# Attention scores from split queries and keys in three f32r passes, with another table of turns and another end

### What is the reference?

```python
x = source                              # (32, 256, 128)
xn = layernorm(x)
q, k, v = (einsum('bld,hdk->bhlk', xn, W) + b for W, b in ((Wq, bq), (Wk, bk), (Wv, bv)))
scores = einsum('bhqd,bhkd->bhqk', q, k) / 8 + triu(-inf, 1)
attn = softmax(scores, axis=2)          # over the queries
att = (attn @ v).heads_joined @ Wc + bc
# FFN on xn: top 2 of 8 experts by softmax(xn @ gate_w.T) + gate_b, and a shared expert
h = swiglu((xn @ w1[e].T + b1[e]) * (xn @ w3[e].T + b3[e]))
ffn = sum over the token's 2 experts of weight * (h @ w2[e].T + b2[e]) + shared(xn)
out = x + att + ffn
```

### What does the change do?

The tile qk becomes two f32r tiles. ScalarE writes the rounded part as it did, and VectorE then subtracts it from the bank and writes the rest, in two operations a turn behind the four parts of its masking; the semaphore qk_lo takes the place of qk_ready where TensorE waits. Each score product is three passes: high by high, low key by high query, high key by low query. The group, expert-weight and routing turns are moved, and the second experts' biases share the room of a tile of the statistics. At the end the last sequence but one is no longer added in DRAM by GpSimd: its sum is read back and added on VectorE, as for the last; and the last routed tiles get their bias ahead of the masks of a turn and are added one turn earlier.

```diff
 def seq_added_at(k, end):
 
-    if k == DS * (end - 1) + 2:
-        return end - 2
     return k // DS - 2 if k % DS == 0 and 0 <= k // DS - 2 < end - 2 else None
+
+
+def duo_added_at(k, end):
+
+    u = Duo(k - 3 if k >= DS * (END_R - 1) + 4 else k - 4, end)
+    return u if u.routed else None
 
 
 def order_of_adds(end):
 
     of_tile, of_seq, n = {}, {}, 0
     for k in range(DS * end + 3):
-        if Duo(k - 4, end).routed:
-            for i in range(2):
-                of_tile[Duo(k - 4, end).r, i] = n
-                n += 1
         b = seq_added_at(k, end)
         if b is not None:
             of_seq[b] = n
             n += 1
+        u = duo_added_at(k, end)
+        if u is not None:
+            for i in range(2):
+                of_tile[u.r, i] = n
+                n += 1
     return of_tile, of_seq, n
...
-        b2_all = sb("b2_all", [P, E * P])
...
+        b2_all = xs[:, 0].rearrange("p t d -> p (t d)")
...
-        last_sum = sb("last_sum", [P, KT, P])
+        last_sum = sb("last_sum", [P, 2, KT, P])
         yout = [sb(f"yout{par}", [P, KT, P]) for par in range(2)]
 
-        qk = sb("qk", [P, 2, 2, L])
+        qk = [sb(f"qk{part}", [P, 2, 2, L], F32R) for part in range(2)]
...
-        group_turns = (0, 1, 2, 3, 5, 6, 7, 9, 10, 11, 14, 15, 17, 18, 19)
-        w13_turns = (4, 8, 12, 16, 20, 22, 23, 24)
-        w2_turns = (26, 27)
-        max_at, softmax_at, first_at, second_at = (9, 21), (10, 22), (11, 23), (12, 24)
-        count_at, place_at, place_first_at, place_second_at = (13, 25), (13, 25), (14, 26), (15, 27)
+        last_but_one = sem("last_but_one")
+
+        group_turns = (0, 1, 2, 4, 5, 6, 8, 9, 10, 14, 16, 17, 18, 20, 21)
+        w13_turns = (3, 6, 7, 15, 19, 22, 23, 27)
+        w2_turns = (11, 24)
+        max_at, softmax_at, first_at, second_at = (9, 22), (10, 23), (11, 24), (12, 25)
+        count_at, place_at, place_first_at, place_second_at = (13, 26), (13, 26), (14, 27), (15, 28)
...
+                    sp.wait_ge(stats_done, GROUPS // 2)
                     sp.dma_start(b2_all[:, :], b2.rearrange("e (a d) -> a (e d)", a=1).to_broadcast([P, E * P])).then_inc(bias_in, 16)
...
             sp.wait_ge(added, 16 * adds)
-            sp.dma_start(last_sum[:, :, :], sum_dram[END_R * L:TOKENS].rearrange("(t p) d -> p t d", p=P)).then_inc(last_in, 16)
-            copy_out(TOKENS // HALVES, END_R * L)
-            sp.wait_ge(y_ready, B)
-            sp.dma_start(out_rows[END_R * L:TOKENS].rearrange("(t p) d -> p t d", p=P), yout[(B - 1) % 2][:, :, :]).then_inc(out_stored, 16)
-            sp.wait_ge(out_stored, 48)
+            sp.dma_start(last_sum[:, :, :, :].rearrange("p s t d -> p (s t) d"),
+                         sum_dram[(B - 2) * L:TOKENS].rearrange("(n p) d -> p n d", p=P)).then_inc(last_in, 16)
+            copy_out(TOKENS // HALVES, (B - 2) * L)
+            for b, done in ((B - 2, last_but_one), (B - 1, y_ready)):
+                sp.wait_ge(done, B if b == B - 1 else 1)
+                sp.dma_start(out_rows[b * L:(b + 1) * L].rearrange("(t p) d -> p t d", p=P), yout[b % 2][:, :, :]).then_inc(out_stored, 16)
+            sp.wait_ge(out_stored, 64)
...
+                if seq_added_at(k, B) is not None and k >= DS * END_R:
+                    add_seq(seq_added_at(k, B))
                 for i in range(2):
                     if duo(k + 2).routed:
                         gather(duo(k + 2), i)
                     if i == 1:
                         scatter_slots(1, k, 0, min(1, scatters_at(1, k)))
-                    if duo(k - 4).routed:
-                        add_tile(duo(k - 4), i)
+                    if duo_added_at(k, B):
+                        add_tile(duo_added_at(k, B), i)
                 scatter_slots(1, k, 1, scatters_at(1, k))
-                if seq_added_at(k, B) is not None:
+                if seq_added_at(k, B) is not None and k < DS * END_R:
                     add_seq(seq_added_at(k, B))
                 scatter_slots(0, k, 0, scatters_at(0, k))
...
-                act.activation(qk[:, x, :, :].rearrange("p j l -> p (j l)"), bank[:, :], ACT.Copy).then_inc(qk_ready, 1)
+                act.activation(qk[0][:, x, :, :].rearrange("p j l -> p (j l)"), bank[:, :], ACT.Copy).then_inc(qk_ready, 1)
...
-                        pe.wait_ge(qk_ready, 2 * k - 1)
+                        pe.wait_ge(qk_lo, 2 * k - 1)
...
-                def first_keys(x, hh):
+                def first_keys(x, hh, n):
                     rows = slice(DK * hh, DK * (hh + 1))
-                    return pe.matmul(p_s[hh][:, x * L:(x + 1) * L], qk[rows, x, 1, 0:P], qk[rows, x, 0, :],
-                                     start=True, stop=True, skip_group_check=True)
-
-                def second_keys(x, hh):
+                    return pe.matmul(p_s[hh][:, x * L:(x + 1) * L], qk[n == 1][rows, x, 1, 0:P], qk[n == 2][rows, x, 0, :],
+                                     start=(n == 0), stop=(n == 2), skip_group_check=True)
+
+                def second_keys(x, hh, n):
                     rows = slice(DK * hh, DK * (hh + 1))
-                    return pe.matmul(p_sk[:, (2 * hh + x) * P:(2 * hh + x + 1) * P], qk[rows, x, 1, P:L], qk[rows, x, 0, P:L],
-                                     start=True, stop=True, skip_group_check=True)
-
-                pe.wait_ge(qk_ready, 2 * k + 2)
+                    return pe.matmul(p_sk[:, (2 * hh + x) * P:(2 * hh + x + 1) * P], qk[n == 1][rows, x, 1, P:L], qk[n == 2][rows, x, 0, P:L],
+                                     start=(n == 0), stop=(n == 2), skip_group_check=True)
+
+                pe.wait_ge(qk_lo, 2 * k + 2)
                 if k >= 1:
                     pe.wait_ge(masked, 4 * k)
-                first_keys(0, 0)
-                second_keys(0, 1)
-                second_keys(1, 1).then_inc(scores_second, 1)
-                first_keys(1, 0).then_inc(scores_first[0], 1)
-                first_keys(0, 1)
+                first_keys(0, 0, 0)
+                second_keys(0, 1, 0)
+                second_keys(0, 1, 1)
+                first_keys(0, 0, 1)
+                second_keys(0, 1, 2)
+                second_keys(1, 1, 0)
+                first_keys(0, 0, 2)
+                second_keys(1, 1, 1)
+                second_keys(1, 1, 2).then_inc(scores_second, 1)
+                for n in range(3):
+                    ins = first_keys(1, 0, n)
+                    if n == 2:
+                        ins.then_inc(scores_first[0], 1)
+                    first_keys(0, 1, n)
                 pe.wait_ge(scores_second, 2 * k + 1)
-                second_keys(0, 0)
-                first_keys(1, 1).then_inc(scores_first[1], 1)
-                second_keys(1, 0).then_inc(scores_second, 1)
+                second_keys(0, 0, 0)
+                first_keys(1, 1, 0)
+                second_keys(0, 0, 1)
+                second_keys(0, 0, 2)
+                first_keys(1, 1, 1)
+                second_keys(1, 0, 0)
+                second_keys(1, 0, 1)
+                first_keys(1, 1, 2).then_inc(scores_first[1], 1)
+                second_keys(1, 0, 2).then_inc(scores_second, 1)
...
-                    pe.wait_ge(qk_ready, 2 * (k + 1) + 2)
+                    pe.wait_ge(qk_lo, 2 * (k + 1) + 2)
...
-                    pe.wait_ge(qk_ready, 2 * (k + 1) + 1)
+                    pe.wait_ge(qk_lo, 2 * (k + 1) + 1)
...
+            def split_qk(k, x):
+                if k >= LAST:
+                    return
+                dve.wait_ge(qk_ready, 2 * k + x + 1)
+                dve.tensor_tensor(qk[1][:, x, :, :].rearrange("p j l -> p (j l)"), (p_qk, p_v)[x][:, :],
+                                  qk[0][:, x, :, :].rearrange("p j l -> p (j l)").bitcast(F32), ALU.subtract).then_inc(qk_lo, 1)
...
                 if b == B - 1:
                     dve.wait_ge(last_based, 1)
-                    base = last_sum[:, :, :]
+                    base = last_sum[:, 1]
                 dve.tensor_tensor(yout[b % 2][:, :, :], p_acc[:, 0:L].rearrange("p (t d) -> p t d", t=KT), base, ALU.add).then_inc(y_ready, 1)
 
-            def base_of_last():
+            def sum_last():
                 dve.wait_ge(last_in, 16)
-                dve.tensor_tensor(last_sum[:, :, :], last_sum[:, :, :], out_bias[:, 2, :].unsqueeze(1).to_broadcast([P, KT, P]),
+                dve.wait_ge(y_ready, B - 1)
+                dve.tensor_tensor(yout[B % 2][:, :, :], yout[B % 2][:, :, :], last_sum[:, 0], ALU.add).then_inc(last_but_one, 1)
+                dve.tensor_tensor(last_sum[:, 1], last_sum[:, 1], out_bias[:, 2, :].unsqueeze(1).to_broadcast([P, KT, P]),
                                   ALU.add).then_inc(last_based, 1)
 
             def dstep(k):
                 u = duo(k)
+                if duo(k - 3).routed and k >= DS * END_R:
+                    add_bias(duo(k - 3))
                 mask_and_max(k, 0)
-                if group_at(k - 1) is not None:
-                    split_xnT(group_at(k - 1))
                 if u.there:
```

(11 more changed lines are left out.)

### Where does the old version spend its time?

One profiled execution on the slowest core, in us unless ns is written; L12 is line 12 of the kernel. 1 busy time (PEld: TensorE's weight loads), 2 busy tenths in 40 slices (PEclk: granted clock), 3 DMA queues, 4 the chain that ended last, 5 costly groups with the idle time before them and its releaser, 6 DMA issues.

```text
span 1142.2 us, 29597 instructions
## 1 busy us (share of the span) xinstructions
PE 1084.7 (95%) x9116; PEld 943.5 (83%) x9116; DVE 775.0 (68%) x3498; ACT 866.3 (76%) x3118; POOL 590.2 (52%) x560
## 2 busy tenths in 40 slices
PE   6889979998999999999999999999999999999994
PEld 4778868877888888888888888888888888888883
DVE  5765666578677676776776776766767767767762
ACT  2676756677778878878888788788788887887883
POOL 2312217875546776667675555554554455554522
PEclk9999989999999999999999999999999999999997
DMA  9575313311112222222222222422212222222213
GB/s 242 176 224 158 107 47 99 107 25 28 26 22 38 39 39 36 35 27 41 36 37 39 43 29 43 110 40 39 41 24 36 39 41 36 41 29 32 38 18 92
DMA packets 91630, 68.53 MB, mean 60 GB/s; under 512 B 17811, under 2 KB 85037, under 8 KB 91350
## 3 DMA queue, kind: packets, MB, share of 16 engines
q0 software_dynamic: 37936, 23.24, 16.4%
q1 hardware_dynamic: 45222, 39.21, 11.4%
q10 hardware_dynamic: 8320, 4.19, 1.4%
HBM read 39.97 MB, written 34.88 MB: 66 GB/s over the span
## 4 chain that ended last, share of the span: by engine, by line
PE 78%; DVE 7%; ACT 7%; issue 3%; DMA 3%; SPq 1%; DVEq 0%; POOL 0%; ACTq 0%; POOLq 0%
PE p_o L922 13%; PE p_acc L936 8%; PE p_sa L867 7%; PE p_h L758 6%; ACT probs L664 5%; PE p_v L758 4%; PE p_v L760 4%; PE p_v L759 4%; PE p_h L760 4%; PE p_h L759 4%; PE p_sk L872 4%; PE p_qk L993 3%; PE p_sb L867 2%; PE p_qk L758 2%; PE p_qk L759 2%
## 5 line engine op out<-in xcount | busy, mean ns | idle before, releaser
L664 ACT ACTIVATE probs<-masked_s,neg_max 128x256 f32<-128x256 f32 (+1 forms) x1024 | 450.9, 447 | 4.7 <-DVE neg_max L1228 4.5
L566 POOL DMA_INDIRECT sum_dram<-yu,slots x144 | 230.1, 1598 | 243.6 <-DMA sum_dram<-yu,slots 115.4
L1257 DVE TENSOR_TENSOR hgl<-p_h,h 128x256 f32<-128x256 f32 x208 | 88.1, 424 | 203.6 <-ACT h L684 200.9
L553 POOL DMA_INDIRECT xu<-xn_dram,slots x144 | 146.7, 1018 | 114.9 <-PE p_o L978 73.8
L684 ACT ACTIVATE h<-p_h 128x256 f32<-128x256 f32 x208 | 77.9, 375 | 165.3 <-PE p_h L760 165.3
L664 ACT ACTIVATION_READ_ACCUMULATOR probs<-masked_s,neg_max 128x1 f32 x1024 | 197.7, 193 | 0.0
L922 PE MATMUL p_o<-probs,vs 128*64 128x256 f32 (+1 forms) x2048 | 194.7, 332 | 2.6 <-ACT aT L696 1.8
L922 PEld LDWEIGHTS p_o<-probs,vs 128*64 128x64 f32 x2048 | 127.2, 136 | 56.2 <-issue 3.4
L872 PE MATMUL p_sk<-qk 64*128 64x128 f32 x1024 | 168.5, 285 | 0.0
L542 POOL DMA_INDIRECT slots_dram<-pairs,slot_row x128 | 126.7, 989 | 60.6 <-issue 37.2
L872 PEld LDWEIGHTS p_sk<-qk 64*128 64x128 f32 x1024 | 142.4, 187 | 5.0
(11 more groups left out here) (195 smaller groups left out, 2703.4 us busy)
## 6 DMA issues: line engine op xcount, KB each, us to landing
xnT_dram<-xnT SPq DMA_DIRECT2D x32, 256.0 KB, 2.6
xT<-xnT_dram SPq DMA_DIRECT2D x30, 256.0 KB
xg<-in_L_attn_source SPq DMA_DIRECT2D x16, 256.0 KB, 3.2
xs<-in_L_attn_source ACTq DMA_DIRECT2D x8, 512.0 KB, 6.2
xn_dram<-xg SPq DMA_DIRECT2D x16, 256.0 KB, 3.5
sum_dram<-yout POOLq DMA_DIRECT2D x31, 128.0 KB
xu<-xn_dram,slots POOLq DMA_INDIRECT x144
sum_dram<-yu,slots POOLq DMA_INDIRECT x144
```

Of the source, the lines that this page charges most:

```text
L553: pool.indirect_dma_start(out=xu[:, u.r % 2, i, :], out_offset=None, in_=xn_dram[:, :], in_offset=bass.IndirectOffsetOnAxis(ap=slots[:, t, ...
L566: pool.indirect_dma_start(out=sum_dram[:, :], out_offset=bass.IndirectOffsetOnAxis(ap=slots[:, 2 * u.r + i, 0:1].bitcast(U32), axis=0), in ...
L664: ins = act.activation(probs[:, k % 2, x, hh, cols], masked_s[:, x, hh, cols], ACT.Exp, bias=neg_max[:, x, hh, kt:kt + 1], scale=-1.0, acc ...
```

### How fast was the old version?

| What | Value |
|---|---|
| time, median of 3 runs | 1144.99 us (1143.06 to 1145.67) |
| profiled execution, its time and its span | 1144.17 us, 1142.2 us |
| PE busy | 1084.7 us, 95% |
| PE weight loads busy | 943.5 us, 83% |
| DVE busy | 775.0 us, 68% |
| ACT busy | 866.3 us, 76% |
| POOL busy | 590.2 us, 52% |
| mean granted TensorE clock, of full speed | 0.989 |
| chain that ended last | PE 78%, DVE 7%, ACT 7%, issue 3%, DMA 3% |
| from 600 to 800 us: PE, DVE, ACT busy | 199.06, 138.48, 162.85 us of 200 |
| from 120 to 200 us: PE busy, granted clock | 67.73 us of 80, 0.94 |

### What happened to the run time?

Slower: a run takes 8.6% more time than it did.

The changed kernel took 1243.3 us (median of 4 runs, 1241.06 to 1244.81) and the kernel before 1145.33 us (median of 4). The ratio is 1.0857 (95% interval 1.0833 to 1.088).

The account below looks back on a forecast made before the run. The prediction took TensorE to bound the kernel from turn 28 to the end. It summed 1145 + 10 (later turns) + 3 (first 28 turns) - 8 (end) = 1150 us, range 1112 to 1198.

Parts of the forecast that it names:

- That TensorE would wait for the subtractions ahead of p_v: From turn 28: the second subtraction would end near 618.2, the projection of v started at 617.64, so TensorE waits.
- That the wait comes back only two turns later, and half of it counts: Back through exponentials, scaling and next masks; a turn at 8.5 us against 8.4, 10 us more over 96 turns.
- That the first 28 turns lose some 3 us: First 28 turns, with gaps on TensorE already: may lose some 3 us in spite of the new table.
- That the scores get shorter, by 0.35 to 0.5 us: Scores of a turn on TensorE: 1.50 us before, 24 passes estimated at 1.0 to 1.15 us.
- passes over 128 columns at another pace: Scores: if these passes don't run at the 256-column pace, scores lengthen and time goes towards 1200 us; no separate chance.
- That the end gains about 8 us: End: one serial add of 3.67 us goes, the chain of adds starts some 4 us earlier; about 8 us.
- That busy time has room for the split: VectorE: two subtractions, about 1.3 us a turn, fit by busy time into 1.99 us idle behind its masks.

### Why was the prediction wrong?

What was measured, by parts. With the table of turns and the end changed alone the kernel takes 1132.5 us. Adding only VectorE's split with its waits gives 1211.0 us (+78.5), adding only the three score passes gives 1156.0 us (+23.5), and both give 1243.3 us (+110.8; the 9 us beyond the two parts arise mainly before turn 28). **The main cause is that VectorE's subtractions read the banks p_qk and p_v, so that TensorE's projection of v has to wait for them, in a loop that closes within one turn.** With the same subtractions reading ScalarE's copy, so that the banks are free before them, the whole changed kernel takes 1163.7 us, 80 us less.

The prediction was 1150 us, 1112 to 1198.

- **That TensorE would wait for the subtractions ahead of p_v: right in kind.** It waits so in 113 of 128 turns. With the split alone the 95 turns from turn 28 to turn 123 took 67 us more than with the table and the end alone. In them TensorE waits 26.0 us for the subtractions and 18.8 us ahead of the scores, where the profile shows no releaser ("issue"). The rest goes with the first pass of p_v after a wait, which stands in the chain with 0.39 us where the passes behind it take 0.12 us: an estimated 26 us in 96 turns (0.27 each), so the three come to 71 us. The wait ahead of the scores drops out of the list of the largest when the banks are freed, so it goes with the other one; what makes it isn't shown.
- **That the wait comes back only two turns later, and half of it counts: wrong, and the step that failed most.** The prediction took the way back through the exponentials, the scaling and the next masks, and put a turn at 8.5 us, 0.1 us more than before. Measured from turn 28 to turn 123, a turn went from 8.49 to 9.46 us, which is 92 us instead of 10. The chain of the changed kernel shows a shorter way: the first expert product on TensorE, ScalarE's copy of it, VectorE's product hgl, which stands between the first part of the masks and the rest, those masks, the subtractions, p_v. It lies within one turn and is 9.34 us long in the turn shown, so each microsecond in it counts in full: the longer scores, 0.25 us, took the turn from 9.22 us (split alone) to 9.46 us. VectorE's order made that path: it idles 0.76 us in the middle of its masks for hgl. No run moved hgl or the subtractions in that order, so what the order alone costs isn't shown.
- **That the first 28 turns lose some 3 us: too small.** The projection of v of turn 28 starts 12.9 us later than in the kernel before. Against the table and the end alone it is 17.0 us later, with the split alone 8.6 us and with the passes alone 1.0 us.
- **That the scores get shorter, by 0.35 to 0.5 us: wrong in sign.** They take 1.75 us instead of 1.50. The estimate let a pass over 128 columns cost half of one over 256 columns; in the trace such passes start 0.11 us apart, against 0.12 us. Twelve passes in each of two row groups at that pace are about 1.4 us. The rest, for which the estimate had no term, lies at places where a group begins or changes its bank: 0.25 us pass from the start of the last pass into p_sa to the first into p_sk (705.74 to 705.99 in the kernel with the three passes alone). What holds TensorE there isn't shown. The prediction named passes over 128 columns at another pace as the case that leads towards 1200 us; alone the three passes are worth 23.5 us. The Trainium skill (TensorE: Matmul & The Clock Gate, section on LDWEIGHTS) says that a weight load's time follows the number of weight columns, in ns their number divided by 1.2. Every one of these passes loads 128 weight columns, so by that page an estimate of 107 ns; the passes start 0.11 us apart, which is near it, but the row of one load is 0.19 us long and overlaps the next. No f32r pass here had another number of weight columns, so that the load sets this pace isn't shown.
- **That the end gains about 8 us: right, and a little small.** The table and the end alone took the kernel from 1146.9 to 1132.5 us. The span from ScalarE's last copy of the heads to the end fell from 15.0 us (1142.2 - 1127.2) to 4.5 us (1130.4 - 1125.9), so some 10 us is the end. In the changed kernel that span is 4.5 us too (1241.1 - 1236.6), and the loss outweighs the gain.
- **That busy time has room for the split: right, and no help.** With the banks freed VectorE does all of it, busy 164.54 us of 200, beside a TensorE that is busy 199.82 us of 200.

### What carries over to other kernels?

Idle time on an engine tells whether added work fits, not when it is done. Before work is put behind an engine's existing order, follow what is released at its end: if that is a bank or a tile that the bounding engine takes next, walk the way back to it through every product in between that the order puts ahead, and see within how many turns it closes. And a matmul pass isn't priced by its moving columns alone: look for rows of passes of the same shape, and count passes.

### What did the runs show of the hardware?

A f32r pass of 64 rows with 128 weight columns took the same pace over 128 moving columns (0.11 us) as over 256 (0.12 us), so three f32r passes over 128 columns (0.33 us) are dearer than the float32 product, two records 0.11 us apart in the trace before; only over 256 columns (0.35 us) are they cheaper than its two records of 0.21 us. A subtraction over 128x512 took as long with both operands in SBUF (694 ns) as with one in a PSUM bank (687 and 682 ns). After a wait of about 0.4 us on TensorE, the first pass stood at 0.39 us in the chain, and more waits, as one of 0.34 us, without a visible releaser followed ahead of the scores; with the split alone, waits of 26.0 us for the subtractions in 96 turns went with a loss of 67 us there, 2.6 times as much.
